# A Mamba layer and a mixture of experts: z of the first four chunks projected in the last four units

## The chip, the cores and the metric

The kernel runs on one core of one Trainium2 chip. The metric is the device time of one execution in microseconds. Before the change three executions gave a median of 4244.46 us (4242.57 to 4247.92).

## The reference

`x` is [4, 2048, 256] in fp32. A bidirectional Mamba block runs over it, with a residual and a layer norm; then a mixture of 8 experts with top-2 routing, again with a residual and a layer norm. The part that the change touches is the first projection, whose output is cut in two:

```python
xn = x * rsqrt(mean(x * x) + eps) * norm_w
xz = xn @ in_proj_w.T                      # 256 -> 1024
xi, z = xz[..., :512], xz[..., 512:]
for each direction:
    xc = silu(causal_dwconv(xi, conv_w, conv_b))        # 4 taps
    dt, Bm, Cm = split(xc @ xproj_w.T)
    delta = softplus(dt @ dtproj_w.T + dtproj_b)
    h[t] = exp(delta[t] * A) * h[t-1] + (delta[t] * xc[t]) * Bm[t]     # 16 states per channel
    y[t] = h[t] . Cm[t] + D * xc[t]
out = (0.5 * (y_f + y_b) * silu(z)) @ out_proj_w.T + x
```

`xi` feeds the convolution, the scan and all that comes of it. `z` is needed only at the very end, where it gates `y`.

## The kernel before

The program has two phases. Phase one (`mamba_moe`) makes `y` and `z` for all tokens and puts both in DRAM; phase two (`experts`) loads them chunk by chunk, gates, projects, and does the experts and both layer norms. A barrier of all engines stands between them.

Phase one knows two grids. A *chunk* `q` (0 to 15) is 512 tokens: the input projection works on chunks. A *unit* `u` (0 to 15) is 1024 tokens in one direction: the scan works on units. Each unit has 64 steps `j`, four channel tiles of 128 channels times 16 states, so phase one has 1024 steps. In a step DVE multiplies `dx` with a broadcast row of `Bm` (L1027) and scans 1024 tokens (L1049, or L1039 where POOL did the product); ACT makes the decay `exp(delta * A)` (L857); PE broadcasts the row into PSUM (`spread`, L559), or turns a product that ACT made (L587), and adds up the states (`reduce`, L597); POOL multiplies the state with `Cm` (L1132), whose rows SP loads by DMA.

Every engine's instructions are written out by hand in the order of the steps, and each engine executes its own in that order. Semaphores couple them. Beside the scan, each unit also prepares what comes later, at fixed steps given by tables of numbers: it convolves the window of unit `u + 1` (`CONV`), makes its `xc`, `dt`, `Bm`, `Cm`, and projects chunk `u + 4` (`front_of`). To project a chunk means:

- `power` (L719): four squares on ACT with a sum each; `root`: 1/sqrt on POOL (L1089, L1091); `scale` (L726): four copies on ACT that multiply `x` with it;
- `turn` (L487): eight transposes on PE into two PSUM banks; `turned` (L736): two copies on ACT into `xnT`;
- `into` (L499): for each of four channel tiles `m` of `xi`, and of four of `z`, two fp32 matmuls of 512 columns into one bank (four records in the trace). `xi_taken` (L745) and `z_taken` (L755) copy the bank to SBUF on ACT, and SP stores it to DRAM (`store_xi`, `store_z`).

All of this goes through two PSUM banks, `work0` and `work1`. `bank_order` lists every use in order; uses take the banks in turn, and `claim` makes PE wait until the use two places before has been copied out.

Since unit 0 needs the xi of chunks 0 and 1, and unit 1 that of 2 and 3, chunks 0 to 3 are projected before the loop (the prologue), each with its xi and then its z; of chunk 3's z three tiles are made there and the fourth at step 0 of unit 0. Chunks 4 to 15 are projected in units 0 to 11, and units 12 to 15 project nothing. z of chunks 0 to 3 has no buffer of its own: it lies in `c_sb` and `dxs` (`z_at`), and the first load of `c_sb` and the first writes of `dxs` wait for its store.

The prologue's chain for unit 0 is: xi of chunks 0 and 1, store, load as window (`load_window`), eight convolutions (`conv`, L514) of three matmuls each, each with a DVE instruction that adds the fourth tap (L1011), `silu_xc` (L763, with a table load), `xdbl` (L526), the splits of its result (L772 to L783), `pre_taken` and the softplus for `delta`, `dx` (L1118), and then step 0.

Of the kernel before, what the change touches and what calls it, by code (L numbers as in the profile page):

```python
# [7 lines left out]
T = 512  # L8
NCH = B * L // T
CT = DI // P  # L10
# [36 lines left out]
Z_AT = (58, 60, 62)  # L47
SKIP_AT = (12, 28, 43, 63)
# [11 lines left out]
def front_of(u):  # L60

    q = u + FRONT
    return q if q < NCH else None
# [7 lines left out]
def bank_order():  # L71

    keys = []
    for q in (0, 1):
        keys += [("turn", q, 0), ("turn", q, 1)] + [("xi", q, m) for m in range(CT)] + [("z", q, m) for m in range(CT)]
    keys += [("conv", 0, c) for c in range(CT)]
    keys += [("turn", 2, 0), ("turn", 2, 1)] + [("xi", 2, m) for m in range(CT)]
    keys += [("conv", 0, c) for c in range(CT, 2 * CT)] + [("z", 2, m) for m in range(CT)]
    keys += [("xdbl", 0, 0), ("xdbl", 0, 1), ("turn_b", 0, 0), ("pre", 0, 0), ("pre", 0, 1)]
    keys += [("turn", 3, 0), ("turn", 3, 1)] + [("xi", 3, m) for m in range(CT)] + [("z", 3, m) for m in range(3)]  # L80
    for u in range(NU):
        v, q = later(u), front_of(u)
        keys += [("z", u + 3, 3)] if u + 3 < NCH else []
        for k in range(CT):
# [4 lines left out]
            if k == 2:  # L89
                keys += [("turn", q, 0), ("turn", q, 1)] if q is not None else []  # L90
                keys += [("xdbl", v, 0), ("xdbl", v, 1), ("turn_b", v, 0)] if v is not None else []
        keys += [("xi", q, m) for m in range(CT)] + [("z", q, m) for m in range(3)] if q is not None else []
# [51 lines left out]
def mamba_moe(nc, x, in_w, out_w, norm_w, conv_w, conv_b, xproj_w, dt_w, dt_b, a_log, d_skip,  # L144
# [13 lines left out]
    with ctx:  # L158
# [3 lines left out]
        with ExitStack() as one:  # L162
# [143 lines left out]
            def z_at(q, m):  # L306

                if q >= 4:
                    return io[:, m, :]
                return (dxs if q % 2 else c_sb)[:, m // 2, half(m % 2)]  # L310
# [14 lines left out]
            def _(sp):  # L325
                def load_x(q):
# [3 lines left out]
                    sp.dma_start(x_at(q)[:, :, :], x_chunk[q, :, :, :]).then_inc(x_loaded[q if q < 4 else 0], 16)  # L330
# [53 lines left out]
                def load_c(u, j, s):  # L384
# [35 lines left out]
                for q in (0, 1, 2):  # L420
# [6 lines left out]
                    for m in range(CT):  # L427
                        store_z(q, m)
# [5 lines left out]
                def unit(u, j, s):  # L434
# [1229 lines left out]
```

## Time and profile before

| | |
|---|---|
| median of three executions | 4244.46 us |
| the profiled execution | 4242.81 us |
| its span | 4241.0 us |
| first instruction of step 0 on DVE | 126.25 us |
| last scan ends | about 3488 us |
| phase two | from there to 4241 us |
| DVE busy | 3820.7 us (90%) |
| POOL busy | 3238.1 us (76%) |
| TensorE's mean granted clock | 0.919 |

A line of a timeline gives when an instruction or a run of equal instructions began and how long it took; the bracket at its end gives how long its engine was idle before it and what released it. A fp32 matmul shows as two records in the trace, and matmuls overlap, so PE's pace is read from who waits for it: ACT's copies out of the two banks. "Granted clock" is 1.00 where TensorE had its higher level, 2.4 GHz, all the time.

### The profile page before, as it was taken

Reading aid. Unit: us, or ns where it says so; the run is one execution under the profiler, and the core shown is the slowest. Engines: PE = TensorE matmul, PEld = TensorE weight load, DVE = VectorE, ACT = ScalarE, POOL = GpSimd, SP = SyncE. Lnnn points to the kernel's source line nnn. Section 1 sums busy time; section 2 is a strip of 40 time slices with the busy share of each in tenths; the row PEclk is TensorE's granted clock in tenths of the full one; section 3 lists DMA queues with packets and bytes.
Section 4 is the critical chain, followed back from the end, with each engine's and each line's share of the span. In section 5 each row is a group of like instructions: output and inputs, shape, how many; then the busy total and the mean of one; then the engine's idle time right before and its main releaser. Section 6 shows DMA issues by size and latency. Waiting matters only on the chain. (4 is left out here: it accounts for less than half of the span.)

```text
span 4241.0 us, 51953 instructions
## 1 busy us (share of the span) xinstructions
PE 3444.8 (81%) x16640; PEld 2235.1 (53%) x16864; DVE 3820.7 (90%) x3339; ACT 2690.8 (63%) x4674; POOL 3238.1 (76%) x1477
## 2 busy tenths in 40 slices
PE   7878788878787888787878888867687667999998
PEld 3455455555555555555555555555455545555554
DVE  1899999999999999999999999999999985676776
ACT  4777778777877787778777777777677651111110
POOL 0899999999999999999999999999999980000000
PEclk9899999999999999999999998989898888999999
DMA  4566666666666666666666666655566654112110
GB/s 143 188 217 210 215 219 230 217 227 207 218 208 216 219 227 216 227 206 217 206 217 216 227 216 222 206 206 199 204 208 210 201 181 153 60 65 83 59 65 15
DMA packets 342819, 789.81 MB, mean 186 GB/s; under 512 B 32008, under 2 KB 157456, under 8 KB 338480
## 3 DMA queue, kind: packets, MB, share of 16 engines
q1 hardware_dynamic: 342576, 786.80, 55.4%
q8 instruction: 124, 2.03, 0.2%
q14 instruction: 119, 0.97, 0.1%
HBM read 709.10 MB, written 77.59 MB: 185 GB/s over the span
## 5 line engine op out<-in xcount | busy, mean ns | idle before, releaser
L1132 POOL TENSOR_TENSOR c_sb<-state,c_sb 128x1024 f32<-128x1024 f32 x1024 | 2445.6, 2409 | 189.5 <-DVE state L1049 186.9
L597 PEld LDWEIGHTS y_ps<-ident,c_sb 128*128 128x128 f32 x8192 | 1030.4, 152 | 469.7 <-issue 296.3
L857 ACT ACTIVATE decay<-delta,neg_a 128x1024 f32<-128x1024 f32 x896 | 1019.6, 1140 | 368.9 <-DVE state L1049 366.0
L597 PE MATMUL y_ps<-ident,c_sb 128*128 128x128 f32 x8192 | 1164.3, 291 | 55.0 <-POOL c_sb L1132 54.3
L1049 DVE TENSOR_TENSOR_SCAN state<-decay,carry,u_ps 128x1024 f32<-128x1024 f32 x448 | 1044.7, 2343 | 12.3
L1049 DVE TENSOR_TENSOR_SCAN state<-decay,u_ps 128x1024 f32<-128x1024 f32 x448 | 1018.1, 2283 | 12.2
L1027 DVE TENSOR_TENSOR u_ps<-dx,u_ps 128x1024 f32<-128x1024 f32 x688 | 831.9, 1209 | 27.5 <-PE u_ps L559 27.5
L559 PE MATMUL u_ps<-parts,row_sel 128*128 128x512 bf16 x1153 | 414.5, 429 | 368.1 <-DVE state L1049 318.8
L1324 POOL TENSOR_SCALAR rs<-mv 128x4 f32<-128x4 f32 x32 | 7.3, 228 | 694.8 <-DVE mv L1497 694.8
L847 ACT ACTIVATE dxs<-dxT,bT 128x128 f32<-128x128 f32 x1664 | 506.2, 388 | 0.0
L1395 PE MATMUL pE<-w_exp,x1T 128*128 128x512 f32 x1024 | 460.4, 598 | 27.8 <-DVE v L1581 27.8
L514 PE MATMUL work<-win,tap_diag 128*128 128x512 f32 x768 | 406.8, 637 | 0.0
L587 PE MATMUL u_ps<-ident,dxs 128*128 128x128 f32 x1664 | 238.7, 290 | 187.6 <-ACT dxs L847 113.6
L1581 DVE SCALAR_TENSOR_TENSOR v<-pE,cw,v 128x256 f32<-128x256 f32 x512 | 247.1, 483 | 152.1 <-PE pE L1395 132.7
L559 PEld LDWEIGHTS u_ps<-parts,row_sel 128*128 128x128 bf16 x1376 | 112.0, 104 | 487.6 <-DVE state L1049 381.8
L871 ACT ACTIVATE carry<-state 128x1 f32<-128x1 f32 x512 | 101.0, 197 | 356.4 <-DVE state L1049 354.5
L1395 PEld LDWEIGHTS pE<-w_exp,x1T 128*128 128x128 f32 x1024 | 188.8, 190 | 248.3 <-issue 189.4
L587 PEld LDWEIGHTS u_ps<-ident,dxs 128*128 128x128 f32 x1664 | 195.1, 148 | 223.5 <-DVE state L1049 136.4
L1126 POOL TENSOR_TENSOR decay<-decay,dx 128x1024 f32<-128x1024 f32 x128 | 302.7, 2365 | 0.1
L499 PE MATMUL work<-xnT,w_in 128*128 128x512 f32 x512 | 242.4, 605 | 16.7 <-ACT io L745 9.6
L1454 ACT ACTIVATE cwT<-pT 8x512 f32<-8x512 f32 x16 | 9.4, 586 | 340.6 <-PE pT L1417 340.6
L514 PEld LDWEIGHTS work<-win,tap_diag 128*128 128x128 f32 x768 | 152.5, 209 | 94.6 <-issue 72.7
(133 smaller groups left out, 3984.1 us busy)
## 6 DMA issues: line engine op xcount, KB each, us to landing
c_sb<-bc_rows SPq DMA_DIRECT2D x1024, 512.0 KB, 6.1
decay<-bc_rows SPq DMA_DIRECT2D x128, 512.0 KB, 3.9
win<-xi_all SPq DMA_DIRECT2D x24, 1030.0 KB, 8.1
xi_all<-io SPq DMA_DIRECT2D x64, 256.0 KB, 2.9
y_half<-ys SPq DMA_DIRECT2D x64, 256.0 KB, 7.5
y_fwd<-y_half SPq DMA_DIRECT2D x64, 256.0 KB, 6.1
y_all<-ys SPq DMA_DIRECT2D x64, 256.0 KB, 7.5
y<-y_all SPq DMA_DIRECT2D x16, 1024.0 KB, 5.4
```

The source lines that it names most:

```text
L514: last = nc.tensor.matmul(bank(key)[:, :], tap_diag[:, d, m, k, :], win[:, h, m, at:at + T], start=(k == 0), stop=(k == PE_TAPS - 1))
L559: last = nc.tensor.matmul(u_ps[s % 2][:, half(h)], row_sel[:, n:n + 1].to_broadcast([P, P]), parts[:, u % 2, half(h)], start=True, stop=True)
L587: last = nc.tensor.transpose(u_ps[s % 2][:, tile(t)], dxs[:, k % 2, tile(t)], ident[:, :])
L597: last = nc.tensor.matmul(y_ps[:, k * P:(k + 1) * P], c_sb[:, r % CRING, k * P:(k + 1) * P], ident[:, :], is_transpose=True, start=(n == 0 ...
L847: last = nc.scalar.activation(dxs[:, k % 2, tile(t)], dxT[:, tile(t)], ACT.Copy, scale=bT[:, u % 2, t, n:n + 1])
L857: nc.scalar.activation(decay[:, s % DECAYS, :], delta[:, g % 2, :], ACT.Exp, scale=neg_a[:, unit_of(u)[2], m, n:n + 1]).then_inc(decay_rea ...
L1027: nc.vector.tensor_tensor(out=u_ps[s % 2][:, :], in0=dx[:, g % 2, :], in1=u_ps[s % 2][:, :], op=ALU.mult).then_inc(drive_done, 1)
L1049: nc.vector.tensor_tensor_scan(state[:, s % RING, way], decay[:, s % DECAYS, way], u_ps[s % 2][:, way], first, ALU.mult, ALU.add).then_inc ...
L1126: nc.gpsimd.tensor_tensor(out=decay[:, s % DECAYS, :], in0=decay[:, s % DECAYS, :], in1=dx[:, g % 2, :], op=ALU.mult).then_inc(pool_drive_ ...
L1132: nc.gpsimd.tensor_tensor(out=c_sb[:, s % CRING, :], in0=state[:, s % RING, :], in1=c_sb[:, s % CRING, :], op=ALU.mult).then_inc(hc_ready, 1)
L1395: last = nc.tensor.matmul(pE[m % BANKS][:, :], x1T[:, slot, k, t * P:(t + 1) * P], w_exp[:, k, e * 2 * DM:(e + 1) * 2 * DM], start=(k == 0 ...
L1581: nc.vector.scalar_tensor_tensor(out=v[:, slot, t, :], in0=pE[m % BANKS][:, (e % 2) * DM:(e % 2 + 1) * DM], scalar=cw[:, slot, t, e:e + 1] ...
```

## The change

z of chunks 0 to 3 is no longer projected in the prologue. `front_of` goes on for units 12 to 15, where `q` is 16 to 19 and stands for chunk `q - 16` (`q % NCH`): these units load x again, norm and turn it again, project four tiles of z at steps 54, 56, 58 and 60 (`Z_LATE_AT`), and no xi. All z goes through `io` now, so the waits of `c_sb` and `dxs` for z's stores are gone. In the prologue chunks 0, 1 and 2 are turned and projected (xi alone) ahead of all eight convolutions; ACT's `power` and `scale` of chunks 1 to 3 move forward between the copies. `power`'s unused output goes to `dxT` there, and no longer to `xnT`.

```diff
 TURN_B_AT = 49
 XI_AT = (54, 55, 56, 57)
 Z_AT = (58, 60, 62)
+Z_LATE_AT = (54, 56, 58, 60)
 SKIP_AT = (12, 28, 43, 63)
 FWD_LOAD_AT = (1, 11, 32, 43)
...
+
+def real(q):
+
+    return q < NCH
+
+
+def z_steps(q):
+
+    return Z_AT if real(q) else Z_LATE_AT
 
 
 def later(u):
@@ -71,25 +81,24 @@
 def bank_order():
...
-        keys += [("turn", q, 0), ("turn", q, 1)] + [("xi", q, m) for m in range(CT)] + [("z", q, m) for m in range(CT)]
-    keys += [("conv", 0, c) for c in range(CT)]
-    keys += [("turn", 2, 0), ("turn", 2, 1)] + [("xi", 2, m) for m in range(CT)]
-    keys += [("conv", 0, c) for c in range(CT, 2 * CT)] + [("z", 2, m) for m in range(CT)]
+    for q in (0, 1, 2):
+        keys += [("turn", q, 0), ("turn", q, 1)] + [("xi", q, m) for m in range(CT)]
+    keys += [("conv", 0, c) for c in range(2 * CT)]
     keys += [("xdbl", 0, 0), ("xdbl", 0, 1), ("turn_b", 0, 0), ("pre", 0, 0), ("pre", 0, 1)]
-    keys += [("turn", 3, 0), ("turn", 3, 1)] + [("xi", 3, m) for m in range(CT)] + [("z", 3, m) for m in range(3)]
+    keys += [("turn", 3, 0), ("turn", 3, 1)] + [("xi", 3, m) for m in range(CT)]
     for u in range(NU):
         v, q = later(u), front_of(u)
-        keys += [("z", u + 3, 3)] if u + 3 < NCH else []
+        keys += [("z", u + 3, 3)] if u > 0 and real(u + 3) else []
         for k in range(CT):
             keys += [("turn_dx", CT * u + k, h) for h in (0, 1)]
             keys += [("pre", CT * u + k + 1, h) for h in (0, 1)] if CT * u + k + 1 < GROUPS else []
             if k < 2 and v is not None:
                 keys += [("conv", v, c) for c in (range(CONVS_FIRST) if k == 0 else range(CONVS_FIRST, 2 * CT))]
             if k == 2:
-                keys += [("turn", q, 0), ("turn", q, 1)] if q is not None else []
+                keys += [("turn", q, 0), ("turn", q, 1)]
                 keys += [("xdbl", v, 0), ("xdbl", v, 1), ("turn_b", v, 0)] if v is not None else []
-        keys += [("xi", q, m) for m in range(CT)] + [("z", q, m) for m in range(3)] if q is not None else []
+        keys += [("xi", q, m) for m in range(CT)] if real(q) else []
+        keys += [("z", q, m) for m in range(len(z_steps(q)))]
...
-            def z_at(q, m):
-
-                if q >= 4:
-                    return io[:, m, :]
-                return (dxs if q % 2 else c_sb)[:, m // 2, half(m % 2)]
+            def last_read(eng, q):
+
+                full(eng, ("z", q, len(z_steps(q)) - 1) if q >= FRONT else ("xi", q, CT - 1))
...
                     freed(sp, ("z", q, m))
-                    sp.dma_start(z_dram[q, :, m * T:(m + 1) * T], z_at(q, m)).then_inc(z_stored[m], 16)
+                    sp.dma_start(z_dram[q % NCH, :, m * T:(m + 1) * T], io[:, m, :]).then_inc(z_stored[m], 16)
...
-                    if s == 0:
-                        for m in range(CT):
-                            sp.wait_ge(z_stored[m], 48)
...
                         load_window(1, 0)
-                    for m in range(CT):
-                        store_z(q, m)
                 store_c(0)
...
                     if u == 0 and j == 1:
                         for m in range(CT):
                             store_xi(3, m)
-                        for m in range(3):
-                            store_z(3, m)
-                    if u > 0 and u + 3 < NCH:
+                    if u > 0 and real(u + 3):
                         if j == 1:
                             store_z(u + 3, 2)
-                    if j == 3 and u + 3 < NCH:
-                        store_z(u + 3, 3)
+                        if j == 3:
+                            store_z(u + 3, 3)
...
+                    q = front_of(u)
+                    for m in range(CT):
+                        if real(q) and j == XI_AT[m] + 3:
+                            store_xi(q, m)
+                    for m, at in enumerate(z_steps(q)):
+                        if j == at + 3:
+                            store_z(q, m)
+                    if j == 45 and u + 1 < NU:
+                        load_x(q + 1)
...
-                    if j == 0 and u + 3 < NCH:
+                    if j == 0 and u > 0 and real(u + 3):
                         into("z", u + 3, 3, (0, 1))
...
-                    if q is not None:
-                        if j == TURN_AT:
-                            turn(q)
-                        for m in range(CT):
-                            if j == XI_AT[m]:
-                                into("xi", q, m, (0, 1))
-                        for m in range(3):
-                            if j == Z_AT[m]:
-                                into("z", q, m, (0, 1))
+                    if j == TURN_AT:
+                        turn(q)
+                    for m in range(CT):
+                        if real(q) and j == XI_AT[m]:
+                            into("xi", q, m, (0, 1))
+                    for m, at in enumerate(z_steps(q)):
+                        if j == at:
+                            into("z", q, m, (0, 1))
...
                 pe.wait_ge(s_ident, 2)
                 turn(0)
                 pe.wait_ge(s_w_in, 16)
-                for q in (0, 1):
+                for q in (0, 1, 2):
                     if q:
                         turn(q)
                     for m in range(CT):
                         into("xi", q, m, (0, 1))
-                    for m in range(CT):
-                        into("z", q, m, (0, 1))
                 pe.wait_ge(s_diags, 1)
-                for c in range(CT):
+                for c in range(2 * CT):
                     conv(0, c, (0, 1, 2))
-                turn(2)
-                for m in range(CT):
-                    into("xi", 2, m, (0, 1))
-                for c in range(CT, 2 * CT):
-                    conv(0, c, (0, 1, 2))
-                for m in range(CT):
-                    into("z", 2, m, (0, 1))
                 pe.wait_ge(s_xproj, 16 * 8)
                 pe.wait_ge(s_drop, 2)
                 pe.wait_ge(s_small, 16 * SMALL)
@@ -702,8 +692,6 @@
                 turn(3)
                 for m in range(CT):
                     into("xi", 3, m, (0, 1))
-                for m in range(3):
-                    into("z", 3, m, (0, 1))
...
-                        nc.scalar.activation(xnT[:, 0, 0:DM], x_at(q)[:, t, :], ACT.Square, accum_out=sq[:, q % 2, t:t + 1]).then_inc(sq_done, 1)
+                        nc.scalar.activation(dxT[:, 0:DM] if q < FRONT else xnT[:, 0, 0:DM], x_at(q)[:, t, :], ACT.Square, accum_out=sq[:, q % 2, t:t + 1]).then_inc(sq_done, 1)
...
                         if k == 0 and q > 0:
-                            full(act, ("z", q - 1, 3) if ("z", q - 1, 3) in PLACE else ("z", q - 1, 2))
+                            last_read(act, q - 1)
...
                     wait(act, xi_stored[m], 16 * q)
-                    if q > 4:
-                        act.wait_ge(z_stored[m], 16 * q)
+                    wait(act, z_stored[m], 16 * (q - FRONT))
...
-                    if q >= 4:
+                    if real(q):
                         act.wait_ge(xi_stored[m], 16 * (q + 1))
                     else:
-                        wait(act, z_stored[m], 16 * (q - 1))
-                    nc.scalar.activation(z_at(q, m), bank(key)[:, :], ACT.Copy).then_inc(free_sem(key), 1)
+                        act.wait_ge(z_stored[m], 16 * (q - FRONT))
+                    nc.scalar.activation(io[:, m, :], bank(key)[:, :], ACT.Copy).then_inc(free_sem(key), 1)
...
-                    if k < 2:
-                        for m in range(CT):
-                            act.wait_ge(z_stored[m], 64)
...
                 power(0)
                 power(1)
                 scale(0)
+                power(2)
                 act.wait_ge(s_norm_w, 16)
                 turned(0)
+                scale(1)
                 for m in range(CT):
                     xi_taken(0, m)
-                scale(1)
-                for m in range(CT):
-                    z_taken(0, m)
                 turned(1)
+                power(3)
+                scale(2)
                 for m in range(CT):
                     xi_taken(1, m)
                 act.wait_ge(s_small, 16 * SMALL)
                 nc.scalar.activation(neg_a[:, :, :, :], neg_a[:, :, :, :], ACT.Exp).then_inc(s_aexp, 1)
-                for m in range(CT):
-                    z_taken(1, m)
-                power(2)
-                scale(2)
                 turned(2)
+                scale(3)
                 for m in range(CT):
                     xi_taken(2, m)
-                for m in range(CT):
-                    z_taken(2, m)
                 silu_xc(0, (0, 1, 2, 3))
                 nc.scalar.preload_act_table_set(EXP_AND_LOG)
...
-                power(3)
-                scale(3)
...
-                for m in range(3):
-                    z_taken(3, m)
                 steps(unit)
...
-                    if j == 14 and q is not None:
+                    if j == 14:
                         root(q)
```

What PE has in a row in the prologue, up to unit 0, before. `L499` is xi or z (eight matmuls for four tiles), `L487` a turn, `L514` convolutions, `L526` xdbl, `L559` the broadcast for a step.

```order
L487 MATMUL work<-ident,xb 128x128 x8
L499 MATMUL work<-xnT,w_in 128x512 x16
L487 MATMUL work<-ident,state 128x128 x8
L499 MATMUL work<-xnT,w_in 128x512 x16
L514 MATMUL work<-win,tap_diag 128x512 x12
L487 MATMUL work<-ident,state 128x128 x8
L499 MATMUL work<-xnT,w_in 128x512 x8
L514 MATMUL work<-win,tap_diag 128x512 x12
L499 MATMUL work<-xnT,w_in 128x512 x8
L526 MATMUL work<-xc,w_x 128x512 x8
```

And PE now, in the same place.

```order
L487 MATMUL work<-ident,xb 128x128 x8
L499 MATMUL work<-xnT,w_in 128x512 x8
L487 MATMUL work<-ident,state 128x128 x8
L499 MATMUL work<-xnT,w_in 128x512 x8
L487 MATMUL work<-ident,state 128x128 x8
L499 MATMUL work<-xnT,w_in 128x512 x8
L514 MATMUL work<-win,tap_diag 128x512 x24
L526 MATMUL work<-xc,w_x 128x512 x8
```

Three blocks of eight matmuls are gone ahead of `xdbl`, and the turn of chunk 2 with its xi stands ahead of the convolutions and no longer between them.

What PE has in a row from the turn of chunk 3 on, where unit 0 begins; `-` is before, `+` now.

```order
 L487 MATMUL work<-ident,state 128x128 x8
-L499 MATMUL work<-xnT,w_in 128x512 x14
-L559 MATMUL u_ps<-parts,row_sel 128x512 x2
-L499 MATMUL work<-xnT,w_in 128x512 x2
-L559 MATMUL u_ps<-parts,row_sel 128x512 x2
+L499 MATMUL work<-xnT,w_in 128x512 x8
+L559 MATMUL u_ps<-parts,row_sel 128x512 x4
```

The first broadcast stood behind seven tiles (14 matmuls) and now stands behind four.

What ACT has in a row at the start of the prologue now: `L707` is `power`, `L714` `scale`, `L724` `turned`, `L732` `xi_taken`.

```order
L707 ACTIVATE dxT,sq<-state 128x256 x4
L714 ACTIVATE xb<-xb,rstd 128x256 x4
L707 ACTIVATE dxT,sq<-state 128x256 x4
L724 ACTIVATE xnT<-work,w_norm 128x512 x2
L714 ACTIVATE state<-state,rstd 128x256 x4
L732 ACTIVATE io<-work 128x512 x4
L724 ACTIVATE xnT<-work,w_norm 128x512 x2
L707 ACTIVATE dxT,sq<-state 128x256 x4
L714 ACTIVATE state<-state,rstd 128x256 x4
L732 ACTIVATE io<-work 128x512 x4
```

`power` of chunk 2 stands ahead of the first `turned`, and `power` of chunk 3 with `scale` of chunk 2 stands between `turned` and the copies of chunk 1's xi; before, neither stood there.

## Rows read from the trace of the kernel before

**Rows 1.** The page, part 1: each engine's busy time and share of the span.
```profile
PE 3444.8 (81%) x16640; PEld 2235.1 (53%) x16864; DVE 3820.7 (90%) x3339; ACT 2690.8 (63%) x4674; POOL 3238.1 (76%) x1477
```

**Rows 2.** Waits of DVE, units 1 to 11 (337 to 2647 us): total, times, longest.
```profile
DVE u_ps L1027 <- PE u_ps L559: 9.1, 11, 1.1
DVE state L1039 <- POOL decay L1126: 6.4, 11, 0.7
```

**Rows 3.** Waits of DVE, units 12 to 15 (2647 to 3487 us).
```profile
DVE u_ps L1027 <- PE u_ps L559: 3.3, 5, 0.9
DVE state L1039 <- POOL decay L1126: 1.3, 3, 0.6
```

**Rows 4.** Busy time by stretch, units 10 and 11, then 12 and 14.
```profile
core 0: us, PE busy (x) PEld busy (x) DVE busy (x) ACT busy (x) POOL busy (x), PEclk, DMA share, GB/s
...
2227.00:2437.00 210.00, 173.38 (x898) 115.72 (x911) 206.98 (x120) 163.25 (x315) 199.12 (x87) 0.91 0.67 224
2437.00:2647.00 210.00, 174.98 (x891) 115.81 (x903) 207.58 (x119) 157.33 (x253) 198.49 (x87) 0.90 0.68 221
2647.00:2857.00 210.00, 157.17 (x857) 109.14 (x869) 207.13 (x121) 157.25 (x298) 198.83 (x85) 0.90 0.60 205
...
3067.00:3277.00 210.00, 162.81 (x867) 110.14 (x880) 207.44 (x120) 156.14 (x294) 198.87 (x85) 0.90 0.63 206
```

**Rows 5.** DVE's timeline before the loop: start us, us, engine line op [idle <-releaser].
```profile
48.21 0.75 DVE L1011 SCALAR_TENSOR_TENSOR xc<-win,taps,work 128x512 f32<-128x512 f32 x1 [28.86 <-PE work L514]
...
55.94 0.75 DVE L1011 SCALAR_TENSOR_TENSOR xc<-win,taps,work 128x512 f32<-128x512 f32 x1 [1.83 <-PE work L514]
67.99 0.75 DVE L1011 SCALAR_TENSOR_TENSOR xc<-win,taps,work 128x512 f32<-128x512 f32 x1 [11.30 <-PE work L514]
...
75.72 0.75 DVE L1011 SCALAR_TENSOR_TENSOR xc<-win,taps,work 128x512 f32<-128x512 f32 x1 [1.83 <-PE work L514]
...
126.25 1.23 DVE L1027 TENSOR_TENSOR u_ps<-dx,u_ps 128x1024 f32<-128x1024 f32 x1 [14.15 <-PE u_ps L559]
```

**Rows 6.** ACT's timeline, chunks 0 and 1, same columns.
```profile
8.16 0.42 ACT L719 ACTIVATE xnT<-state 128x256 f32<-128x256 f32 x1
...
8.70 0.42 ACT L719 ACTIVATE xnT<-state 128x256 f32<-128x256 f32 x1
...
9.11 1.69 ACT L726 ACTIVATE xb<-xb,rstd 128x256 f32<-128x256 f32 x4
12.13 1.48 ACT L736 ACTIVATE xnT<-work,w_norm 128x512 f32<-128x512 f32 x2 [1.33 <-PE work L487]
17.43 0.60 ACT L745 ACTIVATE io<-work 128x512 f32<-128x512 f32 x1 [3.82 <-PE work L499]
...
22.58 0.60 ACT L745 ACTIVATE io<-work 128x512 f32<-128x512 f32 x1 [1.12 <-PE work L499]
...
29.45 0.60 ACT L755 ACTIVATE c_sb<-work 128x512 f32<-128x512 f32 x1 [1.12 <-PE work L499]
...
33.61 0.60 ACT L745 ACTIVATE io<-work 128x512 f32<-128x512 f32 x1 [2.14 <-PE work L499]
```

**Rows 7.** ACT's timeline, from the last z of chunk 2 to the first unit.
```profile
83.19 1.28 ACT L763 ACT_TABLE_LOAD   x1
...
97.70 0.59 ACT L772 ACTIVATE rows<-work 64x512 f32<-64x512 f32 x1 [1.44 <-PE work L526]
...
120.52 0.60 ACT L745 ACTIVATE io<-work 128x512 f32<-128x512 f32 x1 [1.12 <-PE work L499]
121.01 2.17 ACT L857 ACTIVATE decay<-delta,neg_a 128x1024 f32<-128x1024 f32 x2
...
125.75 0.60 ACT L755 ACTIVATE dxs<-work 128x512 f32<-128x512 f32 x1 [1.20 <-PE work L499]
```

**Rows 8.** POOL's and SP's timelines: dx of group 0, window of the second half.
```profile
114.60 2.34 POOL L1118 TENSOR_TENSOR dx<-delta,xc 128x1024 f32<-128x1024 f32 x1
...
41.46 0.54 SPq L358 DMA_DIRECT2D win<-xi_all  x1
```

**Rows 9.** Busy time and granted clock before the loop, columns as in rows 4.
```profile
17.50:83.00 65.50, 62.65 (x156) 27.85 (x154) 7.96 (x19) 22.02 (x45) 1.21 (x2) 1.00 0.44 145
83.00:98.80 15.80, 8.76 (x16) 3.70 (x17) 0.00 (x0) 12.79 (x24) 1.20 (x2) 0.78 0.05 17
```

More of the change, by code:

```diff
@@ L60, in front_of @@
 def front_of(u):
-    q = u + FRONT
-    return q if q < NCH else None
+    return u + FRONT
+def real(q):
+    return q < NCH
+def z_steps(q):
+    return Z_AT if real(q) else Z_LATE_AT
 def later(u):
@@ L329, in load_x @@
                         full(sp, ("turn", q - 1 if q > 4 else 0, 1))
-                    sp.dma_start(x_at(q)[:, :, :], x_chunk[q, :, :, :]).then_inc(x_loaded[q if q < 4 else 0], 16)
+                    sp.dma_start(x_at(q)[:, :, :], x_chunk[q % NCH, :, :, :]).then_inc(x_loaded[q if q < 4 else 0], 16)
                 def store_xi(q, m):
@@ L454, in unit @@
                         load_fwd(u, FWD_LOAD_AT.index(j))
-                    if u + 4 < NCH:
-                        for m in range(CT):
-                            if j == XI_AT[m] + 3:
-                                store_xi(u + 4, m)
-                        for m in (0, 1):
-                            if j == Z_AT[m] + 3:
-                                store_z(u + 4, m)
-                    if j == 45 and u + 5 < NCH:
-                        load_x(u + 5)
+                    q = front_of(u)
[7 more added lines that the diff above has]
+                        load_x(q + 1)
                     if j == 40 and u + 2 < NU:
@@ L671, in _ @@
                 pe.wait_ge(s_w_in, 16)
-                for q in (0, 1):
+                for q in (0, 1, 2):
                     if q:
@@ L890, in unit @@
                         take_y(g - 1)
-                    if j == 0 and u + 3 < NCH:
+                    if j == 0 and u > 0 and real(u + 3):
                         z_taken(u + 3, 3)
@@ L908, in unit @@
                         scale_dx(s + 2)
-                    if q is not None:
-                        if j == 12:
-                            power(q)
-                        if j == 16:
-                            scale(q)
-                        if j == TURN_AT:
-                            turned(q)
-                        for m in range(CT):
-                            if j == XI_AT[m]:
-                                xi_taken(q, m)
-                        for m in range(3):
-                            if j == Z_AT[m]:
-                                z_taken(q, m)
+                    if j == 12:
+                        power(q)
+                    if j == 16:
+                        scale(q)
+                    if j == TURN_AT:
+                        turned(q)
+                    for m in range(CT):
+                        if real(q) and j == XI_AT[m]:
+                            xi_taken(q, m)
+                    for m, at in enumerate(z_steps(q)):
+                        if j == at:
+                            z_taken(q, m)
                     if j == SILU_AT:
@@ L961, in _ @@
                 nc.scalar.activation(neg_a[:, :, :, :], neg_a[:, :, :, :], ACT.Exp).then_inc(s_aexp, 1)
-                for m in range(CT):
-                    z_taken(1, m)
-                power(2)
-                scale(2)
                 turned(2)
+                scale(3)
                 for m in range(CT):
                     xi_taken(2, m)
-                for m in range(CT):
-                    z_taken(2, m)
                 silu_xc(0, (0, 1, 2, 3))
                 nc.scalar.preload_act_table_set(EXP_AND_LOG)
-                power(3)
-                scale(3)
                 for h in (0, 1):
@@ L994, in _ @@
                         make_decay(s)
-                for m in range(3):
-                    z_taken(3, m)
                 steps(unit)
```

## The prediction

> **What bounds the kernel now.** I read the page first, then DVE's waits by stretch, then the busy times by unit, then the timelines of the first 127 us. The page gives DVE the largest share, 90% of the span [rows 1]. DVE's waits say why it isn't more: in units 1 to 11 it waits 9.1 + 6.4 = 15.5 us in 2310 us, and in units 12 to 15 3.3 + 1.3 = 4.6 us in 840 us [rows 2, 3]. So from step 0 to the last scan DVE has work back to back, and phase one ends when it does: at the time of step 0 plus a fixed length. Step 0 starts at 126.25 us [rows 5]. Before that DVE is nearly idle, and the chain goes over PE and ACT; what is cut from that chain moves the whole rest of the program forward, and what is added in units 12 to 15 costs only what DVE is made to wait for. Phase two is not touched; it begins at the barrier.
>
> **The pace of the prologue.** A tile through the two banks takes ACT's idle time and its copy, 1.12 + 0.60 = 1.72 us [rows 6]; ACT is idle in it, so PE sets the pace. A convolution takes 1.83 + 0.75 = 2.58 us on the same reading at DVE [rows 5].
>
> **Part 1, z of chunks 0, 1, 2 out of the prologue.** The last copy of xi of chunk 0 starts at 22.58, that of z at 29.45: 6.87 us for four tiles [rows 6], and PE can't turn chunk 1 before. The same block stands behind chunk 1's xi: another 6.87. z of chunk 2 stands behind the last convolution, taken by DVE at 75.72 + 0.75 = 76.47, and ahead of the table load of silu at 83.19 [rows 5, 7]: 6.72 us. In ACT's queue silu waits behind these four copies and for nothing else. Together 20.46 us.
>
> The turn of chunk 2 and its xi stood between convolutions four and five: 67.99 - 55.94 = 12.05, less the 2.58 of a convolution, is 9.47 us [rows 5]. It moves ahead of the convolutions and costs the same there: nothing gained, nothing lost. What is late next, once z is gone, is the window: its second half was issued at 41.46 behind the stores of chunk 1's xi [rows 8], those stores come some 5 us earlier now, and convolution five, the first that needs it, starts at about 53. That cover is some 10 us wide.
>
> **Part 2, ACT's moved work.** Four squares with their sums, at a pitch of 8.70 - 8.16 = 0.54, are 2.2 us; a scale is 1.69 [rows 6].
> - `power` of chunk 2 now stands ahead of the first `turned`: it runs from 10.80 (9.11 + 1.69) to 12.97, where `turned` began at 12.13. `turned` then finds both banks full and has less to wait in its 1.48. I take 0.6 us lost; bounds 0 and 2.2.
> - `scale` of chunk 1 lies in the 3.82 us that ACT waited for the first xi [rows 6]: nothing. If PE were faster there, 1.7.
> - `power` of chunk 3 and `scale` of chunk 2, 3.9 us, lie between `turned` and the first copy of chunk 1's xi, where ACT waited 2.14 us [rows 6]. The first copy comes 1.8 us late; PE has filled both banks by then and stands until one is free, some 0.8 us beyond what it would have needed. I take 0.8; bounds 0 and 3.9.
> - `scale` of chunk 3 lies in the same 2.14 us wait at chunk 2: nothing.
> - `power` and `scale` of chunk 3 are gone from behind silu. The second copy of `xdbl`'s result waited 1.44 us for PE [rows 7], so that part gives nothing; at best 2 us, if the first half had set the pace.
>
> Silu thus starts 20.46 - 0.6 - 0.8 = 19.1 us earlier, at 64.1, and all up to `dx` follows.
>
> **Part 3, z of chunk 3.** The first broadcast of step 0 stood behind seven tiles. The last of them was full at 125.75, DVE's first product started at 126.25, 0.5 behind it [rows 5, 7]. Now the broadcast follows the fourth tile, full at 120.52 [rows 7]: the product starts at 121.0, 5.2 us earlier. What is late next: `dx` is ready at 114.60 + 2.34 = 116.94 [rows 8], and the first decay, which ACT makes right behind the last xi copy, at 121.01 + 1.1 = 122.1 [rows 7], just as the product ends (121.0 + 1.2 = 122.2). So the whole 5.2 counts, with nothing to spare; bounds 4.6 and 6. The fourth z tile at step 0 of unit 0 also goes; DVE did not wait for it, nothing.
>
> **Part 4, units 12 to 15.** Each gets an x load, four squares and scales, two POOL instructions, a turn with two copies, four tiles of z with their copies, and four stores on SP. On PE that is four tiles of 1.72 and the turn, which with its copies is 9.47 - 6.87 = 2.6: 9.5 us a unit. On ACT 2.2 + 1.7 + 1.5 + 2.4 = 7.8 us. The busiest of these units has PE at 162.8 and ACT at 157.3 of 210 us; with it they come to 172.3 and 165.1, beside 175.0 and 163.3 in units 10 and 11, which carry all of this and four xi tiles too, with DVE at 207 either way [rows 4]. Behind a z tile in PE's queue stand the step's reduction and the next broadcast. Early units bear that with 15.5 / 11 = 1.4 us of waits, the late ones now have 4.6 / 4 = 1.15. I take the difference, 0.25 a unit: 1.0 us in all; bounds 0 and 5.6 (a second set of waits like an early unit's). The four stores queue behind ACT's copies three steps later, and ahead of loads of `c_sb` that run six steps ahead; the early units do the same.
>
> **A rule against it.** The Trainium skill (Perfetto Trace Analysis, section Identifying the Most-Contended Engine) says to find the engine with the highest occupancy and to optimize that one first. The change takes nothing from DVE, so by that reading the time stays at 4243. DVE's 90% is an average, and it has no work over most of the first 126 us [rows 1, 5], so I give this reading little.
>
> **Sum.** 19.1 + 5.2 - 1.0 = 23.3 us less. The profiled execution took 4242.8 us (its span 4241.0, and 1.8 around it), which makes 4219.5; the median of the runs shown is 1.65 us above it, and I go half of that way: **4220 us**.
>
> **The rivals.**
> - *TensorE's clock falls in the new prologue.* The granted clock is 1.00 from 17.5 to 83 us, with PE busy 62.65 of 65.5, and 0.78 in the stretch with idle time before `xdbl` [rows 9]. The new order keeps PE as dense except for the turns, which now follow each other at some 10 us, with 0.8 us of waiting in one. Were the eight xi tiles of chunks 1 and 2 at the lower level (1.2 GHz), each would take 1.72 more: 13.8 us, and the time 4234. The Trainium skill (TensorE: Matmul & The Clock Gate, Part 4: PE-mode transpose) says that a transpose doesn't count as activity of the array in the way a matmul does, which would favour this. Against it: chunk 1's and chunk 2's turns lie in the stretch at 1.00. 5%.
> - *Nothing comes of it, since DVE's work is unchanged*: 4243. It needs slack between the prologue and the loop, and the 14.15 us wait of DVE ahead of step 0 says there is none [rows 5]. 4%.
> - *Slower: the late work is not hidden.* One mechanism: in units 12 to 15 a z tile or turn on PE stands in front of the broadcast for which DVE waits, and each delays DVE by its whole length. 4 x 9.5 = 38 us more, 4242.8 - 24.3 + 38 = 4256. It decides from the point where more than 24 of these 38 us show. Against it are units 1 to 11, which carry more and wait 1.4 us each. 3%.
> - *The change doesn't do what it says* is left with the bounds above: the copies of ACT, and not PE, set the prologue's pace. That is the upper end below.
>
> **How the numbers follow.** The forecast has 88%. With all bounds at their good end (nothing lost on ACT, 2 us gained behind silu, 6 for part 3, no late cost) the gain is 28.5 and the time 4214; with all at their bad end it is 20.46 - 6.1 + 4.6 - 5.6 = 13.4 and the time, from the median, 4231. Both ends at once are unlikely, and the range 4214 to 4231 holds the time more than 8 in 10 times; the rivals lie outside. A measurement of this kernel tells 0.2% (8.5 us) from no change. The forecast and the clock rival are beyond it: faster 0.93, same 0.04, slower 0.03.
>
> **What would show it.** In the changed profile: DVE's first product at 102 us (126.25 - 24.3); the table load of silu at 64; chunk 1's copies of xi late by about 2 us at the first and 1 at the last; the first convolution taken at about 45.4, with all eight at a pitch of 2.58; granted clock 1.00 up to silu; DVE's waits in the last four units at some 5 to 6 us in all. Wrong would be: a wait of the fifth convolution for its window, a gap of DVE behind step 0 for a row of `Cm` or a decay, or waits for the broadcast at steps 54 to 60 of more than a microsecond each.

## The result, and the profile after

The changed kernel takes 4222.4 us (median of five, 4219.78 to 4223.9) against 4246.49 for the kernel before beside it: a ratio of 0.9943, interval 0.9929 to 0.9956. It is faster by some 0.57%. The profiled execution took 4223.78 us, 19.0 us less than the 4242.81 before.

DVE's timeline before the loop, which answers to [rows 5]: the first and the last convolution, then step 0.

```profile
44.83 0.75 DVE L986 SCALAR_TENSOR_TENSOR xc<-win,taps,work 128x512 f32<-128x512 f32 x1 [25.53 <-PE work L514]
...
62.87 0.75 DVE L986 SCALAR_TENSOR_TENSOR xc<-win,taps,work 128x512 f32<-128x512 f32 x1 [1.83 <-PE work L514]
...
101.38 1.23 DVE L1002 TENSOR_TENSOR u_ps<-dx,u_ps 128x1024 f32<-128x1024 f32 x1 [8.78 <-PE u_ps L559]
```

All eight convolutions now stand in a row at 2.58 us, and step 0 begins at 101.38, 24.9 us earlier than at 126.25 [rows 5]. ACT's timeline of the same execution, which answers to [rows 6, 7] (L724 is `turned`, L732 a copy of xi, L750 silu):

```profile
12.57 1.25 ACT L724 ACTIVATE xnT<-work,w_norm 128x512 f32<-128x512 f32 x2
...
17.75 0.60 ACT L732 ACTIVATE io<-work 128x512 f32<-128x512 f32 x1 [2.35 <-PE work L499]
...
23.02 0.60 ACT L732 ACTIVATE io<-work 128x512 f32<-128x512 f32 x1 [1.12 <-PE work L499]
...
28.57 1.05 ACT L732 ACTIVATE io<-work 128x512 f32<-128x512 f32 x2
31.22 0.60 ACT L732 ACTIVATE io<-work 128x512 f32<-128x512 f32 x1 [1.59 <-PE work L499]
32.94 0.60 ACT L732 ACTIVATE io<-work 128x512 f32<-128x512 f32 x1 [1.12 <-PE work L499]
...
42.25 0.60 ACT L732 ACTIVATE io<-work 128x512 f32<-128x512 f32 x1 [1.12 <-PE work L499]
63.69 1.28 ACT L750 ACT_TABLE_LOAD   x1 [20.84 <-DVE xc L986]
64.99 4.26 ACT L750 ACTIVATE xc<-xc,b_conv 128x1024 f32<-128x1024 f32 x4
...
100.87 0.60 ACT L732 ACTIVATE io<-work 128x512 f32<-128x512 f32 x1 [1.12 <-PE work L499]
```

The two copies at 28.57 came together: PE had filled both banks and stood, as the moved squares and scales ran on ACT. Silu's table load comes at 63.69, 19.5 us earlier than at 83.19 [rows 7], and DVE's first product comes 0.51 behind the last xi tile, where it came 5.73 behind it before.

But only 19.0 of the 24.9 us reach the end. DVE's last scans, of the kernel before and then of the changed one:

```profile
3483.66 4.58 DVE L1049 TENSOR_TENSOR_SCAN state<-decay,carry,u_ps 128x1024 f32<-128x1024 f32 x2
```

```profile
3464.41 4.58 DVE L1024 TENSOR_TENSOR_SCAN state<-decay,carry,u_ps 128x1024 f32<-128x1024 f32 x2
```

From step 0 to the end of the last scan it is 3488.24 - 126.25 = 3362.0 us before and 3468.99 - 101.38 = 3367.6 after: the loop is 5.6 us longer. (Phase two is 752.8 and 753.0.) DVE's instructions are the same in number and, but for one kind, in length. That kind is `soft` (63 in the loop), the product that takes two inputs from SBUF. DVE's groups by line, before and then after:

```profile
L1018 DVE SCALAR_TENSOR_TENSOR series<-logs,series 128x1024 f32<-128x1024 f32 x63 | 128.3, 2036 | 0.0
```

```profile
L993 DVE SCALAR_TENSOR_TENSOR series<-logs,series 128x1024 f32<-128x1024 f32 x63 | 131.8, 2092 | 0.0
```

That is 3.5 of the 5.6 us. DVE's waits in the loop rose by 1.7 (21.1 to 22.8), and 1.3 of that is a single wait for a decay at 2411.83, ahead of the last four units. In those four, where the new work is, the waits are 5.3 us, as forecast:

```profile
DVE state L1014 <- POOL decay L1101: 2.9, 5, 0.7
DVE u_ps L1002 <- PE u_ps L559: 2.4, 3, 1.1
```

None of them stands at steps 54 to 60, where the new tiles are: the three for the broadcast are at step 51 of units 12, 13 and 14, where the kernel before has 0.85, 0.85 and 0.77 us too.

So there were two questions: whether the prologue's 24.9 us come from the steps named, and where the 5.6 us in the loop go. To keep runs apart, step 0 and the loop's length are read in each.

### The profile page after: what moved, and what is told of

The parts are those of the page before. It is cut to its first block and busy times, and to the rows that moved or that the text cites. A ratio compares the mean times of both kernels' runs of the same rounds, so it can differ in the third digit from the quotient of the medians.

```text
span 4222.0 us, 52331 instructions
## 1 busy us (share of the span) xinstructions
PE 3474.2 (82%) x16896; PEld 2225.3 (53%) x16896; DVE 3824.8 (91%) x3339; ACT 2706.2 (64%) x4730; POOL 3242.2 (77%) x1485
## 5 line engine op out<-in xcount | busy, mean ns | idle before, releaser
L559 PE MATMUL u_ps<-parts,row_sel 128*128 128x512 bf16 x1376 | 471.8, 429 | 327.1 <-DVE state L1024 294.0
L514 PE MATMUL work<-win,tap_diag 128*128 128x512 f32 x768 | 404.0, 634 | 0.0
L587 PE MATMUL u_ps<-ident,dxs 128*128 128x128 f32 x1664 | 231.1, 284 | 175.3 <-ACT dxs L831 99.9
L559 PEld LDWEIGHTS u_ps<-parts,row_sel 128*128 128x128 bf16 x1376 | 113.4, 105 | 481.0 <-DVE state L1024 377.9
L587 PEld LDWEIGHTS u_ps<-ident,dxs 128*128 128x128 f32 x1664 | 188.8, 145 | 211.5 <-DVE state L1024 125.6
L499 PE MATMUL work<-xnT,w_in 128*128 128x512 f32 x512 | 249.6, 615 | 17.4 <-ACT io L732 9.9
L514 PEld LDWEIGHTS work<-win,tap_diag 128*128 128x128 f32 x768 | 152.3, 209 | 94.9 <-issue 73.4
```

The costliest lines, as they stand in the source:

```text
L514: last = nc.tensor.matmul(bank(key)[:, :], tap_diag[:, d, m, k, :], win[:, h, m, at:at + T], start=(k == 0), stop=(k == PE_TAPS - 1))
L559: last = nc.tensor.matmul(u_ps[s % 2][:, half(h)], row_sel[:, n:n + 1].to_broadcast([P, P]), parts[:, u % 2, half(h)], start=True, stop=True)
L587: last = nc.tensor.transpose(u_ps[s % 2][:, tile(t)], dxs[:, k % 2, tile(t)], ident[:, :])
```

## The experiments

**Repeats of both kernels.**

> The kernel before, profiled a second time. Asked: the changed kernel has step 0 on DVE 24.9 us earlier, but its last scan only 19.3 us earlier, and in the loop DVE's soft product (63 of them) was 2.09 us long where it was 2.04. Theory A (the loop's length wanders from run to run, with where POOL's and DVE's work meet): this run's loop, from step 0 to the last scan, differs from the 3362.0 us of the first profile by one to several us, and the soft product's mean with it. Theory B (the late work costs it): the loop repeats within 0.5 us.

Step 0 at 126.53, the loop 3362.4, `soft` 127.8 us. The loop repeats within 0.4 us, which is what theory B said.

> The changed kernel, profiled a second time. Step 0 again at 101.4 us within 0.3. Theory A: the loop from step 0 to the last scan, 3367.6 us in the first profile, is now anywhere from 3362 to 3368. Theory B: 3367.6 again within 0.5.

4222.2 us in its single run; step 0 at 102.96, the loop 3365.8, `soft` 129.4. The loop is 1.8 us off the first profile, as theory A allows and theory B does not. Step 0 was expected within 0.3 of 101.4 and is 1.6 late. 1.0 of it stands in the first tiles: the second xi copy comes at 20.61, not 19.59, and from there to silu both take 44.1 us. The granted clock is shown as 1.00 in that stretch in both executions, so what delays the tile is left open. The rest comes from `xdbl` on, where the granted clock does differ: from 72 to 82 us it is 0.98 in the first profile and 0.88 in the repeat. The changed kernel's loop is longer than before in both profiles, by 5.6 and 3.5 us, and theory A's scatter alone doesn't cover it: 3362.0 and 3362.4 on one side, 3365.8 and 3367.6 on the other.

**The late work left out.**

```diff
-                    if j == TURN_AT:
+                    if real(q) and j == TURN_AT:
                         turn(q)
...
-                    for m, at in enumerate(z_steps(q)):
+                    for m, at in enumerate(z_steps(q) if real(q) else ()):
```

> The changed kernel without the work of the last four units: no x load, turn or z there, and z of chunks 0 to 3 is not computed (z of chunks 4 to 7 is stored in its place, 16 more stores in units 0 to 3). Step 0 at 101.4. Theory A (late work hidden): the last four units take as long as with it, within 1.5 us; DVE's waits in them 4.6 us in all, as before the change, against 5.3 with it. Theory B (late work costs the 5.6 us missing): they are some 4 to 6 us shorter, and the whole loop is at 3362.

4219.3 us; step 0 at 101.09, loop 3363.9, `soft` 127.3. This kernel leaves out z of chunks 0 to 3. Over the five executions that have the late work and nothing else changed in the loop (the two of the changed kernel, e5, e6 and e7 below) the loop is 3367.6, 3365.8, 3365.8, 3362.5 and 3366.1, a mean of 3365.6. Of the 3.4 us by which that lies above the kernel before (3362.2 over its two), 1.7 go with the late work and 1.7 stay without it; with one execution of e3, and 5 us between the extremes of the five, this is a split by estimate.

The expectation named the last four units. From the first `soft` of unit 12 to the end of the last scan it is 806.8 us here, and 810.7, 808.6, 810.7, 808.2 and 810.8 in the five. Against the first profile that is 3.9 us, which is more than theory A allowed. But the kernel before, which has no late work either, takes 806.4 there in one profile and 809.3 in the other, so one execution can't settle it. DVE's waits in these units are 4.9 without the late work and 5.3 with it; the rest of the difference is `soft`. Its second to last product, for one, takes 3.77 us without the late work (as in the kernel before, 3.77 and 3.75), 4.5 in four of the five with it, and 2.15 in e6. Neither theory holds as it was put.

**Part 3 alone**, on the kernel before:

```diff
-    keys += [("turn", 3, 0), ("turn", 3, 1)] + [("xi", 3, m) for m in range(CT)] + [("z", 3, m) for m in range(3)]
+    keys += [("turn", 3, 0), ("turn", 3, 1)] + [("xi", 3, m) for m in range(CT)]
...
-                for m in range(3):
-                    into("z", 3, m, (0, 1))
```

> The kernel before with part 3 alone: z of chunk 3 leaves the prologue and step 0 of unit 0 and is made in unit 12; z of chunks 0 to 2 stays in the prologue, in the order before. By the prediction step 0 comes 5.2 us earlier, at 121.0. A rival, that the first decay or dx is late next, has it between 121.6 and 123. Another, that the first broadcast keeps waiting for something else, leaves 126.2.

```profile
121.11 1.23 DVE L1029 TENSOR_TENSOR u_ps<-dx,u_ps 128x1024 f32<-128x1024 f32 x1 [7.61 <-PE u_ps L563]
```

121.11 for the forecast 121.0, 0.51 behind the last xi copy at 120.60; the loop 3362.4, 4238.2 us. Both rivals fall.

**Convolutions back between; ACT's order back; both.** The first is an edit on PE alone, the second on ACT alone:

```diff
+                    if q == 2:
+                        pe.wait_ge(s_diags, 1)
+                        for c in range(CT):
+                            conv(0, c, (0, 1, 2))
```

```diff
                 scale(0)
-                power(2)
...
                 turned(1)
-                power(3)
-                scale(2)
...
+                power(2)
+                scale(2)
                 turned(2)
-                scale(3)
                 for m in range(CT):
                     xi_taken(2, m)
+                power(3)
+                scale(3)
```

> The changed kernel with the first four convolutions put back between chunk 1's xi and the turn of chunk 2, where they stood before; ACT's order as changed. By the prediction the place of chunk 2's block gives nothing and costs nothing: step 0 at 101.4 within 0.5. Rival: to have the three chunks ahead of the convolutions was itself a gain, since turn and copies then follow at once: step 0 one to two us later.

4220.8 us, step 0 at 101.85: within 0.5, and 0.3 of it stands in the second tile again. The place of chunk 2's block is worth nothing that can be told from that scatter.

> The changed kernel with ACT's power and scale of chunk 2 put back behind chunk 1's xi and the exp, and those of chunk 3 behind chunk 2's xi; PE's order as changed. The work of 2.2 and 1.7 us and POOL's root of 1.4 between them then stand ahead of chunk 2's turn with no cover: 5.2 us more, less the 1 to 1.4 us that the moved work costs where it is now. Step 0 at 105.2 to 105.6. Rival (ACT's order doesn't matter, PE sets the pace anyway): 101.4.

4228.4 us, step 0 at 110.52: 9.1 later than changed, and 5 later than expected. PE's timeline of this run, then four stretches of its busy times (behind the five engines' busy times stands the granted clock, here 0.67, 0.50, 0.50 and 1.00):

```profile
38.93 1.97 PE L487 MATMUL work<-ident,state 128*128 128x128 f32 x8 [6.02 <-ACT state L714]
41.77 9.48 PE L499 MATMUL work<-xnT,w_in 128*128 128x512 f32 x16 [0.87 <-ACT xnT L724]
```

```profile
35.00:38.90 3.90, 0.00 (x0) 0.00 (x0) 0.00 (x0) 2.43 (x8) 1.21 (x2) 0.67 0.45 115
38.90:42.00 3.10, 2.20 (x9) 1.83 (x10) 0.00 (x0) 1.37 (x2) 0.00 (x0) 0.50 0.58 207
...
44.00:46.00 2.00, 2.00 (x3) 0.67 (x2) 0.00 (x0) 0.44 (x1) 0.00 (x0) 0.50 0.00 0
...
48.00:51.00 3.00, 3.00 (x8) 1.33 (x7) 0.00 (x0) 1.05 (x2) 0.00 (x0) 1.00 0.23 87
```

PE idles 6.02 us for `scale`, its turn begins at 38.93 and not 32.73 (6.2 us), and meanwhile the granted clock falls: from the turn to the first xi tile TensorE is at its lower level, 1.2 GHz, and chunk 2's turn and xi take 12.36 us to the start of the last copy and not 9.52 (2.8 us more). That is the clock rival of the prediction, brought about by an idle PE; with chunk 2's block ahead of the convolutions, ACT's moved work is what prevents it.

The loop of this run is 3362.5, as short as in the kernel before, though its program from step 0 on is that of the changed kernel and only starts 9 us later. So of the 9.1 us 6.0 show in the time.

> Both at once: four convolutions between chunk 1's xi and chunk 2's turn, and ACT's power and scale of chunks 2 and 3 behind chunk 1's and chunk 2's xi. The convolutions cover them, so that nothing is lost at chunks 0 and 1: step 0 0.9 to 1.4 us earlier than changed, at 100.0 to 100.5. Rival: as in the run with ACT's order back alone, 105.

4222.1 us, step 0 at 102.81, not 100.0 to 100.5. With chunk 1's xi in 33.33 - 24.01 = 9.3 us against 9.9 in the changed kernel it gains the 0.6 that ACT's moved work costs there; but its second xi copy came at 20.58, as late as in the repeat, and the rest at `xdbl`. Against that repeat (102.96) the gain is 0.15, against the expected 0.9 to 1.4. The prologue's edges scatter by more than this edit is worth. The rival, 105, falls: with four convolutions to cover them, `power` and `scale` can stay behind the copies, and the granted clock is 1.00 from 32 to 62 us. So ACT's new order is needed only where PE has nothing to do in the meantime.

**xi of chunk 3 into the loop.**

```diff
+                    if u == 0 and j < CT:
+                        into("xi", 3, j, (0, 1))
...
+                    if u == 0 and j < CT:
+                        xi_taken(3, j)
...
                 turned(3)
-                for m in range(CT):
-                    xi_taken(3, m)
```

> The changed kernel with the four xi tiles of chunk 3 moved out of the prologue into steps 0 to 3 of unit 0, one a step, behind the step's broadcast, their stores at steps 4 to 7. The first broadcast then waits for nothing on PE; what is late next is dx, ready at some 97.1: step 0 at 97.2, 4.2 us earlier than changed, and DVE busy from there on. Rival: the tiles delay the broadcasts of steps 1 to 3 by 1.7 us each on PE, and what step 0 gains is lost again at DVE within four steps.

```profile
98.92 1.23 DVE L1002 TENSOR_TENSOR u_ps<-dx,u_ps 128x1024 f32<-128x1024 f32 x1 [4.89 <-POOL dx L1093]
...
109.90 1.23 DVE L1002 TENSOR_TENSOR u_ps<-dx,u_ps 128x1024 f32<-128x1024 f32 x1 [1.75 <-PE u_ps L559]
```

Step 0 now waits for `dx`, as theory said (98.92, later than 97.2 since the second tile and `xdbl` are late as in the repeat), but 1.75 us are lost at step 3, where the broadcast stood behind a tile whose bank ACT had not emptied. Each theory had half. 4219.1 us, loop 3367.1.

> The changed kernel with xi tiles 0 and 1 of chunk 3 left in the prologue (the copy of tile 1 behind the three first decays) and tiles 2 and 3 at steps 0 and 1 of unit 0, behind the broadcasts. In the run with one tile a step, step 0 came at 98.9, but DVE then waited 1.75 us at step 3 for the broadcast, since a tile's copy stood behind the wait for scan 0 in ACT's queue. Theory: with two tiles ahead that wait is gone; step 0 between 97.5 and 99 and no wait of DVE over 0.5 us in the first ten steps. Rival: the first broadcast now stands behind two tiles at TensorE's lower clock and comes as late as before: step 0 at 100 or later.

Step 0 at 98.24, and no wait of DVE in the next ten steps; 4219.1 us, loop 3365.9. That is 3.1 us at step 0 (101.38 - 98.24).

**The soft product moved.** This is where most of the 5.6 us went. In the changed kernel at unit 1, DVE and then POOL:

```profile
337.41 3.85 DVE L993 SCALAR_TENSOR_TENSOR series<-logs,series 128x1024 f32<-128x1024 f32 x1
341.18 2.33 DVE L1024 TENSOR_TENSOR_SCAN state<-decay,carry,u_ps 128x1024 f32<-128x1024 f32 x1
...
392.97 1.20 DVE L993 SCALAR_TENSOR_TENSOR series<-logs,series 128x1024 f32<-128x1024 f32 x1
```

```profile
335.51 4.67 POOL L1107 TENSOR_TENSOR c_sb<-state,c_sb 128x1024 f32<-128x1024 f32 x2
343.60 2.36 POOL L1107 TENSOR_TENSOR c_sb<-state,c_sb 128x1024 f32<-128x1024 f32 x1 [3.42 <-DVE state L1024]
...
393.13 3.26 POOL L1107 TENSOR_TENSOR c_sb<-state,c_sb 128x1024 f32<-128x1024 f32 x1 [0.56 <-DVE state L1024]
```

The product at 337.41 is issued while POOL works off two instructions, which end at 340.2; it ends at 341.26, 1.1 us behind them. The one at 392.97 meets an idle POOL and takes 1.20, and POOL's instruction that starts inside it takes 3.26 where others take 2.36. So the two exclude each other. All 16 products of this trace that take 3.85 us or more end like this: 1.1 us behind the end of the POOL instruction that follows the running one. It isn't always so. In unit 2 the third group's product was issued during the first of three POOL instructions; DVE and then the second of the three:

```profile
655.17 2.78 DVE L993 SCALAR_TENSOR_TENSOR series<-logs,series 128x1024 f32<-128x1024 f32 x1
```

```profile
656.83 3.33 POOL L1107 TENSOR_TENSOR c_sb<-state,c_sb 128x1024 f32<-128x1024 f32 x1
```

It ends at 657.95, 1.1 us behind the running one (656.87), and the next POOL instruction is the one that is lengthened. What decides whether the product waits for one or for two is open. The edit, for two steps:

```diff
-                    if o == START[j // NS] + 7 and g + 1 < GROUPS:
+                    if o == START[j // NS] + (9 if j < NS else 7) and g + 1 < GROUPS:
...
-                        if o == START[j // NS] + 8:
+                        if o == START[j // NS] + (10 if j < NS else 8):
```

> The changed kernel with DVE's soft product (two inputs in SBUF) one step later in the first group of each unit (step 9 for 8), and POOL's add behind it one step later too. Theory (DVE's instruction of two SBUF inputs can't start while POOL has instructions back to back, and waits out POOL's backlog): the 16 products of the first groups, 3.9 to 4.5 us each now, fall to 1.2 to 2, so that the 63 products take 90 to 100 us in all, not 132, and the loop is 30 to 40 us shorter, some 3330. Rival (the product is slow at that place for its data or its address): it stays at 3.9, and the loop at 3366.

> The same two steps later (step 10, the add at step 11). Theory: POOL's backlog of step 8 is gone by either step, so the same as one step later within 5 us; if one step later still shows 2 to 3 us a product, two steps later has 1.2 to 1.6. Rival as there: 3366.

One step later gave 4250.9 us: the loop is 3394.4 and the 63 products take 148.9 us. Two steps later gave 4199.1: loop 3344.2, products 98.4. DVE and POOL in e10, and in e11, at the same place:

```profile
336.76 4.59 DVE L1024 TENSOR_TENSOR_SCAN state<-decay,carry,u_ps 128x1024 f32<-128x1024 f32 x2
341.26 3.94 DVE L993 SCALAR_TENSOR_TENSOR series<-logs,series 128x1024 f32<-128x1024 f32 x1
```

```profile
337.13 6.99 POOL L1107 TENSOR_TENSOR c_sb<-state,c_sb 128x1024 f32<-128x1024 f32 x3
```

```profile
342.71 2.35 DVE L1024 TENSOR_TENSOR_SCAN state<-decay,carry,u_ps 128x1024 f32<-128x1024 f32 x1
344.98 1.20 DVE L993 SCALAR_TENSOR_TENSOR series<-logs,series 128x1024 f32<-128x1024 f32 x1
```

```profile
336.69 7.01 POOL L1107 TENSOR_TENSOR c_sb<-state,c_sb 128x1024 f32<-128x1024 f32 x3
345.14 5.74 POOL L1107 TENSOR_TENSOR c_sb<-state,c_sb 128x1024 f32<-128x1024 f32 x2 [1.44 <-DVE state L1024]
```

In e10 the product stands behind two scans in a row, for step 9 has no product of DVE's. That time is too short for POOL to work off its run, which lasts from 337.13 to 344.12 and covers the product. In e11 a product and a scan lie between, and POOL has been idle for 1.4 us when the product comes. All 16 products of the first groups take 1.20 there. The data and the addresses are the same in all three runs, so the cause holds and the rival falls. The expected numbers don't hold: one step later was wrong, in sign too, and two steps later the loop is 23.4 us shorter and not 30 to 40. The products' busy time fell by 33.4 us, but DVE's waits rose by 7.8, and three more products of the second groups now meet POOL (4.2 to 4.3 us each).

Nor is all that e10 lost in the first groups. They rose from 59.6 to 64.5 us, the second groups from 22.5 to 37.7, and DVE's waits by 8.8, with 9.9 us for a product that PE turned (L587), on which DVE had not waited before.

**Both gains together, timed.**

> The changed kernel with both edits that gained: two xi tiles of chunk 3 in steps 0 and 1 (step 0 at 98.2) and the soft product of a unit's first group two steps later (4199.1 us in a single run). If the two add up: 3 us from the one, 23 from the other, 4222.4 - 26 = 4196; ratio to the kernel before 0.988. Rival: the earlier start shifts where POOL and DVE meet, as it did from the kernel before to the changed one, and more products of the second group come out at 4.3 us each (3 us a piece, up to 16 of them): up to 4225.

4199.65 us (median of four, 4198.8 to 4203.14), ratio to the kernel before 0.990, interval 0.9883 to 0.9916. The changed kernel's is 0.9943 (0.9929 to 0.9956), so it beats both kernels. It is 3.7 us above the expected 4196. Step 0 at 98.18; the loop is 3347.5, with `soft` at 103.3:

```profile
L996 DVE SCALAR_TENSOR_TENSOR series<-logs,series 128x1024 f32<-128x1024 f32 x63 | 103.3, 1639 | 0.0
```

Beside e11, 3.4 us gained at step 0 came with a loop 3.3 longer: `soft` took 4.9 more and the waits 1.3 less. That is the rival's mechanism, at part of its size. So the two gains did not add up, and beside e11's single run (4199.1) the two tiles show no gain in the time.

## Why the prediction was right, and where it was off

The time, 4222.4, lies in the range and 2.4 us above the forecast of 4220; the direction and the mechanism held. In the profiled executions, from which the sum was made, 19.0 us came for the 23.3 of the sum: 0.6 more than forecast at step 0, and 4.8 less behind it. That the median comes nearer to the forecast is luck of the runs: it lies 1.4 us below the profiled execution.

- *DVE's back-to-back work makes phase one end a fixed time after step 0.* Right to 5.6 us in 3362, and this is the step that failed in size: the length is not fixed. `soft` meets POOL at other moments when the program ahead of it moves.
- *z out of the prologue, chunk 2's block moved at no cost* (20.46 us; 9.47 either way). Silu came 19.5 us earlier for the 19.1 forecast; the block took 9.31 us ahead of the convolutions, and e5 with it between them differs by 0.5.
- *ACT's moved work, 0.6 and 0.8.* The last xi copy of chunk 0 came 0.44 late. Of chunk 1's copies the first came 1.4 late and the last 0.6, for the 1.8 and 0.8 forecast. That this order also keeps TensorE's clock up where chunk 2's block stands ahead of the convolutions was not seen: e6.
- *Part 3, 5.2 us.* 5.73 - 0.51 = 5.22, and alone in e4 5.1.
- *Late work, 1.0 us.* DVE's waits in the last four units are 5.3 for the forecast 5 to 6, but the mechanism behind the term, a tile in front of the broadcast at steps 54 to 60, did not show: no wait stands there. The term was sized by waits alone, and missed what shows as a longer instruction: e3 puts the whole at some 1.7, with a scatter of that size or more.
- *The window's cover, the first decay, the row of `Cm`*: none showed as a wait.
- *The rivals.* "Nothing comes of it" and "not hidden" fell. The clock did not fall in the changed kernel up to silu (1.00 from 17.7 to 62.8 us); an idle PE brought it about in e6.

Of the 24.9 us at step 0, 5.6 were given back in the loop: 3.5 in `soft`, 1.7 in waits, 0.4 spread. By the estimate from e3 some 1.7 of it belong to the late work. For the rest the runs show that it comes with when the loop starts, or what runs in its first units; e6, which starts later and has 3362.5, speaks for the start, but it is one execution.

## What to carry to other kernels

Where one engine is busy through the loop and idle ahead of it, the chain ahead of it is worth its full length, and work that is needed only at the end can be paid for in units that have room; check that moving other engines' work doesn't leave PE idle in the new order. Count the busy time of an instruction by its place and not by its mean: a group whose single instructions take 1.2 or 3.9 us hides a wait that is counted as busy time. One step's shift of such an instruction was worth +28 us, and two steps' -23, so such a shift is to be tried and not reasoned out.

## What the runs showed of the hardware

- A DVE instruction with two fp32 inputs in SBUF (128x1024) takes 1.20 us alone, and 3.85 to 4.5 us where POOL has instructions back to back; a POOL product that starts during it takes 3.26 us, not 2.36. DVE's scans and its product with an input in PSUM keep their 2.35 and 1.21 us beside the same POOL instructions. The Trainium skill (GPSIMD Engine Reference, section 1. Specifications) says that GpSimd shares its SBUF interfaces with VectorE, with contention for DVE instructions with two SBUF inputs. The traces agree, and put the price at the rest of the running POOL instruction and, in the 16 longest cases of the changed kernel, the whole of the next one.
- TensorE's granted clock: in e6 PE idled 6.02 us, and then the clock was 0.50 (1.2 GHz) from 38.9 to 46 us and 1.00 again from 48 us on; chunk 2's turn and xi took 2.8 us more. In the changed kernel, with the turns of three chunks some 10 us apart and PE otherwise busy (42.5 of 45.1 us), it stayed at 1.00.
- ACT's table load takes 1.28 us before and after [rows 7], and costs no more than that: it ends at 64.97 and silu begins at 64.99.
